# Reordering the head of a convolution and LoRA-FFN kernel: LoRA product ahead of the convolution, a bias preset in PSUM, and half of the next group's convolution ahead of the FFN

### Which function is being tuned?

```
# x (128, 32, 512): 128 sequences, 32 channels, length 512; all float32
conv = grouped_conv1d(x, weight (32, 8, 9), groups=4, padding=4)       # 9 taps, 8 channels per group
c    = conv + (cond_128 @ c_weight.T)[:, :, None] + fside_S_0[None, :, None]
h    = einsum('bsd,nrd->nbsr', c, lora_A)                              # 8 adapters of rank 16
lora = einsum('nbsr,nor->bso', h, lora_B * (2 * lora_weights)[:, None, None])
out  = x + c @ W.T + bias + lora                                       # W (512, 512)
```

### Which lines change?

- SyncE's queue issues B and A first, then x of group 0, W, the left part of x of group 1, the FFN bias and the right part of group 1 (it was issued behind the moves of group 0 before).
- The LoRA product runs ahead of the convolution, into ps_conv, and ACT copies it to a part of xp that is loaded only later (`lora_t`). conv(0,0) now uses ps_y, and conv(0,1) uses ps_conv.
- ACT writes group 0's channel bias into ps_conv bank by bank; conv(0,1) accumulates on it (start=False), and ACT evicts it with plain copies in place of DVE's additions.
- W is transposed into ps_y. DVE adds the LoRA product there; ACT's rounding and DVE's subtraction read ps_y.
- conv(1,0) runs ahead of the first FFN product, and conv(1,1) behind channel 2; DVE's turns and evictions of group 1 move accordingly. Groups 2 and 3 are as before.
- Two of the Toeplitz copies go from ACT to POOL; DVE transposes B, and makes the bias, ahead of all turns. The moves wait on two semaphores a channel. The filler matmuls (`keep_busy`) are now two of 512 columns each in place of eight of 128.

```diff
-    WARM_UP = 2
+    AHEAD = 5
...
-        wnat_t = w_nat
+        lora_t = xp[:, C - KT:C, PAD:PAD + L]
...
+        def evicted(n):
+            return QUADS * (n + 1) - (QUADS if n > 1 else 0)
+
         def conv_banks(g, b):
-            return ps_y if g == 0 and b == 1 else ps_conv
+            return ps_y if g == 0 and b == 0 else ps_conv
...
-            sp.dma_start(xp[:, 0:CG, PAD:PAD + SPLIT_COL], x[:, 0:CG, 0:SPLIT_COL]).then_inc(x_left_in[0], LANDED)
-            sp.dma_start(xp[:, 0:CG, PAD + SPLIT_COL:PAD + L], x[:, 0:CG, SPLIT_COL:L]).then_inc(x_right_in[0], LANDED)
             for q in range(QUADS):
                 sp.dma_start(b_nat[q * SQ:(q + 1) * SQ].rearrange("j i k r -> j i (k r)"),
                              lora_b[2 * q:2 * q + 2].rearrange("i (j k) r -> j i (k r)", j=SQ)).then_inc(b_in, LANDED)
             sp.dma_start(a_nat[:], lora_a.rearrange("i r l -> (i r) l")).then_inc(a_in, LANDED)
+
+            def load_half(g, side):
+                cols = (slice(0, SPLIT_COL), slice(SPLIT_COL, L))[side]
+                sp.dma_start(xp[:, g * CG:(g + 1) * CG, PAD + cols.start:PAD + cols.stop], x[:, g * CG:(g + 1) * CG, cols]
+                             ).then_inc((x_left_in, x_right_in)[side][g], LANDED)
+
+            load_half(0, 0)
+            load_half(0, 1)
             for t in range(MT):
                 sp.dma_start(w_nat[:, t, :], ffn_w[t * P:(t + 1) * P, :]).then_inc(w_in[t], LANDED)
+            load_half(1, 0)
             sp.dma_start(ffn_bias_rows[:], ffn_bias.rearrange("(a m) -> a m", a=1).to_broadcast([P, M])
                          ).then_inc(ffn_bias_in, LANDED)
-            sp.dma_start(xp[:, CG:2 * CG, PAD:PAD + SPLIT_COL], x[:, CG:2 * CG, 0:SPLIT_COL]
-                         ).then_inc(x_left_in[1], LANDED)
+            load_half(1, 1)
...
-                sp.wait_ge(conv_ready, QUADS * (HALVES * g + b + 1))
+                if g == 0 and b == 1:
+                    sp.wait_ge(conv_ready_act, QUADS)
+                else:
+                    sp.wait_ge(conv_ready, evicted(HALVES * g + b))
                 for o in channels:
                     wait_for(sp, lo_ready, nth(g - 1, o + 1))
-                    sp.dma_start(ct[b * P // 2:(b + 1) * P // 2, o, :], conv[o:P:CG, b, :, :]).then_inc(ct_in[o], LANDED)
+                    sp.dma_start(ct[b * P // 2:(b + 1) * P // 2, o, :], conv[o:P:CG, b, :, :]).then_inc(ct_in[b][o], LANDED)
...
-            sp.dma_start(xp[:, CG:2 * CG, PAD + SPLIT_COL:PAD + L], x[:, CG:2 * CG, SPLIT_COL:L]
-                         ).then_inc(x_right_in[1], LANDED)
...
+            pool.wait_ge(toep_dve, 1)
+            for a in (2, 3):
+                repeat_toep(nc.gpsimd.tensor_copy, a).then_inc(toep_pool, 1)
+                pool.wait_ge(toep_pool, a - 1)
...
-            for a in (2, 3):
-                repeat_toep(nc.scalar.copy, a).then_inc(toep_act, 1)
             act.wait_ge(lw_ps, 1)
-            nc.scalar.mul(lw_scaled[:], ps_conv[:, 1, 0:1], LORA_SCALE).then_inc(lw_ready, 1)
+            nc.scalar.mul(lw_scaled[:], ps_conv[:, 3, 0:1], LORA_SCALE).then_inc(lw_ready, 1)
...
+            act.wait_ge(bias_ready, 1)
+            def take_lora(a):
+                act.wait_ge(lora_ps, a + 1)
+                nc.scalar.copy(lora_t[:, a, :], ps_conv[:, a, :]).then_inc(lora_taken, 1)
+
+            def write_preset(a):
+                act.wait_ge(lora_taken, a + 1)
+                nc.scalar.copy(ps_conv[:, a, :].rearrange("p (w n) -> p w n", n=SQ),
+                               conv_bias[:, 0, a * SQ:(a + 1) * SQ].unsqueeze(1).to_broadcast([P, PER_BANK, SQ])
+                               ).then_inc(preset, 1)
+
+            take_lora(0)
+            for a in range(1, QUADS):
+                take_lora(a)
+                write_preset(a - 1)
+            write_preset(QUADS - 1)
             for t in range(1, MT, 2):
                 act.wait_ge(w_in[t], LANDED)
                 for lt in range(KT):
                     permute_l(nc.scalar.copy, w_perm[:, t, :], w_nat[:, t, :], lt).then_inc(w_perm_act, 1)
-            for lt in range(KT):
-                act.wait_ge(wnat_ps, lt + 1)
-                nc.scalar.copy(wnat_t[:, lt, :], ps_conv[:, lt, :]).then_inc(wnat_ready, 1)
+            act.wait_ge(conv_ps, HALVES)
+            for a in range(QUADS):
+                nc.scalar.copy(conv[:, 1, :, a * SQ:(a + 1) * SQ],
+                               ps_conv[:, a, :].rearrange("p (w n) -> p w n", n=SQ)).then_inc(conv_ready_act, 1)
             for lt in range(KT):
                 act.wait_ge(weff_ready, lt + 1)
-                nc.scalar.copy(wt_hi[:, lt, :], ps_conv[:, lt, :]).then_inc(wt_hi_ready, 1)
+                nc.scalar.copy(wt_hi[:, lt, :], ps_y[:, lt, :]).then_inc(wt_hi_ready, 1)
...
+            dve.wait_ge(chan_in, LANDED)
+            nc.vector.tensor_copy(chan_wide[:].rearrange("g (r o) -> g r o", o=CG),
+                                  chan_nat[:].unsqueeze(1).to_broadcast([GROUPS, ROWS, CG])).then_inc(chan_wide_ready, 1)
+            dve.wait_ge(b_in, LANDED * QUADS)
+            nc.vector.transpose(bt[:].rearrange("k (j m) -> k m j", j=SQ),
+                                b_nat[:].rearrange("j i k r -> j k i r")).then_inc(bt_ready, 1)
...
+            dve.wait_ge(chan_ps, 1)
+            nc.vector.tensor_copy(chan_rows[:], ps_y[:, 0, C:C + GROUPS]).then_inc(chan_rows_ready, 1)
+            dve.wait_ge(bias_ps, 1)
+            dve.wait_ge(chan_rows_ready, 1)
+            nc.vector.tensor_tensor(conv_bias[:], ps_y[:, 3, :].rearrange("p (g n) -> p g n", g=GROUPS),
+                                    chan_rows[:].unsqueeze(2).to_broadcast([P, GROUPS, N]), ALU.add
+                                    ).then_inc(bias_ready, 1)
...
-                wait_for(dve, hi_ready, nth(g, 0))
+                if g == 1 and b == 0:
+                    for o in range(CG):
+                        dve.wait_ge(ct_in[0][o], LANDED)
+                else:
+                    wait_for(dve, hi_ready, nth(g, 0))
...
+            for i in range(len(CHUNKS)):
+                turn(0, i)
             dve.wait_ge(bias_ready, 1)
             conv_evict(0, 0)
-            conv_evict(0, 1)
+            turn(1, 0)
+            turn(1, 1)
             for lt in range(KT):
-                dve.wait_ge(wnat_ready, lt + 1)
-                dve.wait_ge(lora_ps, lt + 1)
-                nc.vector.tensor_tensor(ps_conv[:, lt, :], wnat_t[:, lt, :], ps_y[:, lt, :], ALU.add
+                dve.wait_ge(lora_taken, lt + 1)
+                dve.wait_ge(wnat_ps, lt + 1)
+                nc.vector.tensor_tensor(ps_y[:, lt, :], ps_y[:, lt, :], lora_t[:, lt, :], ALU.add
                                         ).then_inc(weff_ready, 1)
             for lt in range(KT):
                 dve.wait_ge(wt_hi_ready, lt + 1)
-                nc.vector.tensor_tensor(wt_lo[:, lt, :], ps_conv[:, lt, :], wt_hi[:, lt, :].bitcast(F32), ALU.subtract
+                nc.vector.tensor_tensor(wt_lo[:, lt, :], ps_y[:, lt, :], wt_hi[:, lt, :].bitcast(F32), ALU.subtract
                                         ).then_inc(wt_lo_ready, 1)
-            for g in range(GROUPS - 1):
+            turn(1, 2)
+            turn(1, 3)
+            y_out(0, 0)
+            conv_evict(1, 0)
+            y_out(0, 1)
+            y_out(0, 2)
+            conv_evict(1, 1)
+            for o in range(3, CG):
+                y_out(0, o)
+            for g in range(1, GROUPS - 1):
...
-                if g > 0:
-                    pe.wait_ge(conv_ready, QUADS * n)
+                if n == 1:
+                    pe.wait_ge(preset, QUADS)
+                elif n == 2:
+                    pe.wait_ge(conv_ready_act, QUADS)
+                elif n > 2:
+                    pe.wait_ge(conv_ready, evicted(n - 1))
                 banks = conv_banks(g, b)
                 for k in range(REACH):
                     for q in range(QUADS):
                             rows = slice(a * SQ, (a + 1) * SQ)
                             mm = nc.tensor.matmul(banks[q * SQ:(q + 1) * SQ, a, :], toep[rows, g, k, :],
                                                   xt[rows, first:first + PER_BANK, :],
-                                                  start=(k == 0), stop=(k == REACH - 1))
+                                                  start=(k == 0 and n != 1), stop=(k == REACH - 1),
+                                                  skip_group_check=(n == 1))
...
-            def keep_busy(times):
-                for _ in range(times):
-                    nc.tensor.matmul(ps_conv[:, 0, 0:P], ident[:], ident[:], start=True, stop=True)
...
-            keep_busy(WARM_UP)
+            keep_busy()
...
+            keep_busy()
+            pe.wait_ge(ctxw_in, LANDED)
+            nc.tensor.transpose(ps_conv[:, 2, 0:C], ctxw_nat[:], ident[0:C, 0:C]).then_inc(ctxw_ps, 1)
+            pe.wait_ge(lw_spread_ready, 1)
+            pe.wait_ge(lw_in, LANDED)
```

(67 more changed lines are left out.)

### What did one profiled run look like?

The page is one execution under the profiler, slowest core; times in us unless marked ns, Lnnn a source line. Parts: engine busy times, 40 slices in busy tenths (PEclk is TensorE's granted clock), DMA queues, the critical chain, the costliest instruction groups (busy, mean ns, idle before and its releaser), DMA issues.

```text
span 137.7 us, 2969 instructions
## 1 busy us (share of the span) xinstructions
PE 132.2 (96%) x1243; PEld 95.6 (69%) x1243; DVE 69.5 (50%) x101; ACT 31.4 (23%) x59; POOL 81.8 (59%) x63
## 2 busy tenths in 40 slices
PE   5999999699999999999999999999999999999992
PEld 4885664387486588885674888864856888888891
DVE  3379488954882352397532822793725332223231
ACT  2523809753000007060000045300000193000000
POOL 2001930599999998779994039969970089900000
PEclk9999999999999999999999999999999999999999
DMA  4999936889999829999046575730087488033052
GB/s 55 329 317 344 368 111 152 211 201 325 288 400 243 265 74 231 335 327 396 33 102 167 193 182 142 293 151 8 21 201 231 104 205 310 23 130 152 5 199 105
DMA packets 17334, 27.30 MB, mean 198 GB/s; under 512 B 1672, under 2 KB 6440, under 8 KB 17320
## 3 DMA queue, kind: packets, MB, share of 16 engines
q1 hardware_dynamic: 15024, 22.82, 54.9%
q10 hardware_dynamic: 2296, 4.28, 9.8%
HBM read 10.31 MB, written 8.39 MB: 136 GB/s over the span
## 4 chain that ended last, share of the span: by engine, by line
PE 92%; DMA 3%; DVE 2%; issue 0%; ACTq 0%; DVEq 0%
PE ps_y L465 64%; PE ps_conv L453 18%; DMA ctxw_nat<-in_L_cond_c_weight_dram 3%; PE ps_y L532 3%; PE ps_y L453 2%; PE ps_conv L478 2%; DVE wt_lo L413 2%; PE ps_y L503 1%; PE ps_conv L525 1%; DVE ps_conv L409 1%; PE ps_y L499 0%; PE ps_conv L508 0%; DVE xp L438 0%; ACTq L277 0%; PE ps_conv L496 0%
## 5 line engine op out<-in xcount | busy, mean ns | idle before, releaser
L254 POOL TENSOR_TENSOR ct_lo<-ct,ct_hi 128x512 fp32r<-128x512 f32 x32 | 40.5, 1298 | 25.4 <-ACT ct_hi L289 25.4
L383 DVE TENSOR_TENSOR xp<-ps_y,xp 128x512 f32<-128x512 f32 x31 | 21.2, 684 | 40.6 <-PE ps_y L465 40.6
L249 POOL TENSOR_TENSOR xp<-xp,ffn_bias_rows 128x1024 f32<-128x1024 f32 x16 | 37.9, 2401 | 1.3 <-DVE xt L362 1.3
L465 PE MATMUL ps_y<-wt_hi,ct_hi 128*128 128x512 f32 (+1 forms) x132 | 35.4, 390 | 1.1 <-ACT ct_hi L289 1.1
L289 ACT CAST ct_hi<-ct 128x512 fp32r<-128x512 f32 x32 | 19.6, 621 | 70.1 <-DMA ct<-conv 69.3
L465 PE MATMUL ps_y<-wt_lo,ct_hi 128*128 128x512 f32 (+1 forms) x132 | 34.9, 385 | 0.1
L465 PE MATMUL ps_y<-wt_hi,ct_lo 128*128 128x512 f32 (+1 forms) x132 | 34.5, 383 | 0.0
L465 PEld LDWEIGHTS ps_y<-wt_hi,ct_hi 128*128 128x128 f32 x132 | 23.9, 188 | 11.5 <-issue 5.0
L465 PEld LDWEIGHTS ps_y<-wt_lo,ct_hi 128*128 128x128 f32 x132 | 24.4, 188 | 5.6 <-DVE wt_lo L413 0.7
L465 PEld LDWEIGHTS ps_y<-wt_hi,ct_lo 128*128 128x128 f32 x132 | 24.4, 188 | 4.9
L372 DVE TENSOR_TENSOR conv<-ps_conv,conv_bias 128x512 f32<-128x512 f32 x28 | 17.4, 684 | 14.8 <-PE ps_conv L453 14.8
(11 more groups left out here) (48 smaller groups left out, 37.1 us busy)
## 6 DMA issues: line engine op xcount, KB each, us to landing
ct<-conv SPq DMA_DIRECT2D x64, 128.0 KB, 2.5
out_dram<-xp SPq DMA_DIRECT2D x15, 512.0 KB, 3.4
xp<-in_x_dram ACTq DMA_DIRECT2D x2, 2048.0 KB, 12.3
xp<-in_x_dram SPq DMA_DIRECT2D x2, 1040.0 KB, 8.7
xp<-in_x_dram SPq DMA_DIRECT2D x2, 1008.0 KB, 7.1
w_nat<-in_L_ffn_W_dram SPq DMA_DIRECT2D x4, 256.0 KB, 7.0
b_nat<-in_L_ffn_lora_B_dram SPq DMA_DIRECT2D x4, 64.0 KB, 6.5
a_nat<-in_L_ffn_lora_A_dram SPq DMA_DIRECT2D x1, 256.0 KB, 6.5
```

The costliest lines, as they stand in the source:

```text
L249: nc.gpsimd.tensor_tensor(part, part, ffn_bias_rows[:].unsqueeze(1).to_broadcast([P, 2, M]), ALU.add).then_inc(xres_ready, 1)
L254: nc.gpsimd.tensor_tensor(ct_lo[:, o, :], ct[:, o, :], ct_hi[:, o, :].bitcast(F32), ALU.subtract).then_inc(lo_ready, 1)
L383: nc.vector.tensor_tensor(row, ps_y[:, n % QUADS, :], row, ALU.add).then_inc(y_ready, 1)
L465: mm = nc.tensor.matmul(ps_y[:, bank, cols], c[:, n % CG, lt * P:(lt + 1) * P], w[:, lt, cols], start=(lt == 0 and c is ct_hi and w is wt_hi),
```

### What were the times without the change?

| | |
|---|---|
| median of 3 runs (lowest to highest) | 139.62 us (139.34 to 140.24) |
| profiled execution: its time; span | 139.49 us; 137.7 us |
| PE, PE weight loads | 132.2 us (96%), 95.6 us (69%) |
| DVE, ACT, POOL | 69.5 us (50%), 31.4 us (23%), 81.8 us (59%) |
| chain of waits, by engine | PE 92%, DMA 3%, DVE 2% |
| DVE, one 128x512 operation with a PSUM operand | 684 ns (eviction), 695 ns (sum of the weights) |
| ACT, one 128x512 copy out of PSUM | 600 ns |
| median, issue to landing, ct move; A; B; a tile of W | 2.5; 6.5; 6.5; 7.0 us |
| granted TensorE clock | 1.0 in every stretch |

### What happened to the run time?

The kernel now needs 1.0% less time.

| | before | after |
|---|---|---|
| median of 20 runs (lowest to highest) | 140.06 us (139.28 to 140.65) | 139.31 us (137.82 to 140.81) |
| ratio, 95% interval | | 0.9899 (0.987 to 0.9928) |
| profiled execution: its time; span | 139.49; 137.7 us | 140.76; 139.0 us |

The ratio leaves out the nine of the changed kernel's 20 runs that took 140.06 us or more; by the medians of all runs it is 0.995, and the profiled execution is one of the nine, so its span is longer than before. Forecast were 136.2 us and a range that ended at 138.4.

What follows compares the result with a forecast made beforehand. The prediction took TensorE as the bound (PE busy 96%): the FFN starts at about 26.0 us as before with 3.33 us less behind it, so 139.6 - 3.3 = 136.3 us. It predicted 136.2 us, range 134.9 to 138.4.

Steps and rivals of the forecast that it cites:

- the forecast's 26.0: FFN start in group 0: about 26.0 us, as before the change, but with 3.33 us less PE work behind it.
- The LoRA product fits in the wait for x: Head, ahead of conv(0,0): the product, 3.45 us before the change, hides in the wait; conv(0,0) starts near 12.4.
- x was not the bound: Head: x, issued behind A and B, can be turned only from about 10, so conv(0,0) starts near 12.4.
- the 11.3 us at the upper end of the forecast's landing time: Load of group 1's left half: 8.76 + 8.7 to 11.3 says it lands at 17.5 to 20 us.
- 3.33 for a half of the convolution: Head convolutions: 3.33 us per half of group 1; conv(0,1) ends at about 19.2, conv(1,0) runs from 22.3 to 25.7.
- The first FFN product: Start of group 0's FFN: the moved channel arrives near 24.5, is rounded by 26, and the FFN starts at about 26.0.
- Bound by TensorE: Whole kernel: PE busy 96% of the span, chain of waits 92% PE; after the head, only remaining PE work moves the time.
- The way to the other side that was named: Head: late B holds in-order DVE, conv(0,0) starts past 15, group 1's half comes late: about 141 us; slower had chance 0.06.

### Why was the prediction wrong?

The direction was right by the ratio, the size was not: 136.3 us was summed, and the changed kernel took 139.31 (137.82 to 140.81), 0.9899 of the time before; the same kernel measured again gave 0.9952 (0.9897 to 1.0008). The main cause, in the executions that were profiled, is the late head: the first half of group 0's convolution started at 15.6 to 16.0 us in three profiles, where 12.4 was forecast, and the second half ended at 23.3 to 23.7, where 19.2 was forecast and 19.05 was measured before the change. In the first of these profiles the FFN started 4.8 us after the forecast's 26.0, and 4.5 of that was there at the end of the second half. With group 1's first half put back behind channel 2 and the rest of the change left in, the kernel took 1.0213 of the time before (1.0122 to 1.0305, four runs): the reordered head costs about 2%, and the early half of group 1 takes back 2.6 to 3.2% by the changed kernel's two ratios. Both sizes are rough, as two of those four runs were 2 us longer than the others at a mean granted clock of 0.976; in the profiles the early half is worth 1.5 us (group 2's convolution starts at 64.08 with it and 65.58 without, where the head ended within 0.2 us).

- **"The LoRA product fits in the wait for x": this step failed.** The forecast took its duration from the trace before, 3.45 us, where it ran behind the convolution with weight loads of 190 ns; to fit ahead of 12.4 it had to start by 8.95. Moved into the head it ran at half rate: weight loads of about 335 ns for most of its eight passes, and 5.08 to 5.49 us on the chain. And it started at 10.47, since TensorE works its queue in order and the two long fillers took 3.8 us of it ahead of the taps and the context weights; with 128-column fillers it started at 8.45 on the chain. So the product ended 3.2 to 3.6 us late, 1.5 from its start and 1.6 to 2.0 from its rate, and group 0's convolution started right behind it. The row of granted clock says 1.0 over the whole head in these profiles, but the trace of the changed kernel holds no record of the clock ahead of 14.48 us, and the loads change from 337 to 190 ns at 14.5; what shows the half rate is the duration of a load and the spacing of like matmuls. The Trainium skill, TensorE: Matmul & The Clock Gate, section What's actually happening, says that "the default state is throttled, and activity releases the throttle"; the loads that went from 335 to 190 ns within the product agree with it.
- **x was not the bound.** The first two turns ended at about 13.5, not 12.4, because DVE made the channel bias first; TensorE came 2.4 us after them. Nor was x late for group 1: its left half was turned from 21.80, straight behind DVE's evictions (the 11.3 us at the upper end of the forecast's landing time stands in no row). With the LoRA product left out the convolution started at 12.41, right behind the turn. That kernel still took 0.9912 of the time before, no less than the changed one. In its profile TensorE stood for 3.99 us and the convolution began at a granted clock of 0.50, which cost 1.6 us of the head start, and the first moved channel took 3.91 us; why its median shows nothing of the rest is open. So the product is shown to hold up the start of the convolution, and not shown to set the time of a median execution.
- **"3.33 for a half of the convolution" was too little in the head.** The second half of group 0 and the first of group 1 each hold a stretch of 1.1 to 1.4 us without a weight load, at the same matmul in all three profiles; the first made the end of group 0's convolution about 1 us later. With 56 instructions fewer ahead of it that gap stood 5 matmuls past the convolution's end, in the transposes, and with 8 weight loads fewer it stood 8 earlier in the convolution. Counted from the start it follows the 228th or 229th weight load in all eight profiles, that before the change too, where it was 0.50 us long and TensorE did not fall idle. So the gap follows the count of instructions and not a semaphore. That it is the reload of the instruction stream is argued from this, and from the packets of 16 KB on the instruction queue, of which one starts 2.6 us ahead of the first load behind the gap in the changed kernel (19.92 and 22.50) and 2.5 before the change (15.32 and 17.86). The Trainium skill, Runtime: NRT & Kernel Launch, section Instruction fetch mechanics, gives the same blocks of 16 KiB and calls the cost of a crossing "mostly hidden"; if these are such crossings, the trace agrees for the kernel before, and differs in the changed kernel, at 1.1 to 1.4 us each.
- **The first FFN product: the chain behind the second half of group 0 held in the changed kernel.** The forecast allowed 6.8 us from the end of that half to the rounding of the first moved channel (19.2 to 26); measured were 6.5 (23.73 to 30.27). The median move of 2.5 us was too short, as this one took 3.8 (issued at 25.83, rounded from 29.65); slack in the rounding made up for it. In variants it took 2.29, 3.89, 3.91 and 5.02 us.
- **"Bound by TensorE" left out GpSimd.** In the three variants whose head was earlier (short fillers, 56 instructions fewer, no LoRA product) the chain of waits of group 0 runs along GpSimd for 27.8 us, from the rounding of the first channel. In these and in the three profiles of the changed kernel alike, group 2's convolution starts 34.5 us behind GpSimd's first split of a channel (64.84 and 30.34 in the changed kernel), while TensorE's own row from the first FFN product takes 34.0. So a still earlier FFN start pays only if the first channel is rounded earlier too. With the fewest instructions and the product at full rate, in an execution of 137.70 us, the head kept to the forecast (12.17 and 18.7), but the channel was rounded at 27.13 instead of 26, and group 2's convolution started 1.5 us later than the forecast implies.
- **What held:** from the start of group 2's convolution to the end the spans are equal, 74.2 us before (137.7 - 63.5) and after (139.0 - 64.8), so the change acts only ahead of it. And the early half fills time in which TensorE had stood for the moved channel: in the kernel with it put back, TensorE had nothing from its last transpose at 24.9 to 28.25.
- **The way to the other side that was named** (B late, holding up DVE, so that the convolution starts past 15 and the kernel takes 141 us) did not happen by that path: B landed 2.1 us after its issue instead of 6.5, and was turned by 5.67. A start past 15 and executions up to 140.8 us came about all the same, by TensorE's own row of work.

What stays open: the changed kernel's executions spread over 3 us, those of the kernel before over 1.4 to 2.2, and all three profiles of the changed kernel are of long ones, 140.2 us and more. That the short ones reach the full rate earlier in the head would fit (the execution of 137.70 us above had the LoRA product in 3.60 us, with 56 instructions fewer), and then their miss would be the moved channel and not the head; but no profile shows it for the changed kernel.

### What carries over to other kernels?

A duration read in mid-kernel can't be moved to the head: price it from rows of the head, where like matmuls and weight loads may take twice as long though the granted clock reads 1.0. Work put into a wait is free only if it ends before the wait does, so add up the in-order engine's whole row of work there, fillers too, and not only the item that is moved. When that engine's row gets shorter, look which engine is next: here GpSimd was within 0.5 us of it. Where such a change gains little, put back one part alone: here that showed a part that gains 1 to 3% beside one that costs about 2%.

### What did the runs show of the hardware?

- Two of three convolutions of 96 small matmuls in a row (a weight load and a matmul each, 35 ns apart) had stretches of 1.1 to 1.4 us without a weight load or a wait for data, as if the supply of instructions ran out; the same convolutions alone between FFN products take 3.33 us without a gap. The first gap follows the 228th or 229th weight load in all eight profiles; moving its place took only a change in the number of instructions.
- After 3.99 us without a matmul the granted clock stood at 0.50 in the stretch from 12.4 to 15.7 us, at half rate: the convolution took 4.9 us in place of 3.3, half of what leaving out the work in front of it had gained.
- In the profiles with no record of the clock in the first 13 us, it reads 1.00 there while weight loads of 128 columns take 335 ns, as against 190 ns later.
